# The last element's rows reach the second layer's first slot by a product with ones and zeros, and the dummy products behind the second attention go

## The diff under test

For the last element alone:

- The attention output goes through transposes, division and projection in two halves (`half_tokens`, `half_turn`, `half_project`), the first of them inside the pipeline of heads; the last two groups of heads write to another bank.
- Its rows are transposed for the routing before they are normalised. The logits come from `rstd * (x @ w - mean * sum(w)) + b`, with the sums of `w` worked out earlier (`wless`).
- VectorE works out the positions (`place_last`) and compares them with the numbers 0 to 139, so that `into` is a 112 x 140 matrix of ones and zeros.
- The first slot without the last element's rows is loaded early; a product with a shifted unit matrix puts it into a bank as columns (`first_columns`), and a product of the last element's rows with `into` is added to the same bank (`last_columns`). Two copies take it to the expert's input.
- The scatter is still made; slot 1 waits for it, and the first slot is loaded again for its token numbers and weights.
- All `keep_clock` calls behind the second attention go.

In the first layer the order of some steps changes: expert weights are loaded one element earlier, the empty slots of layer two are written later, and the gate's steps (`gate_norm`, `gate_turn`, `gate_logits`) and the route scatter stand elsewhere in the loop over the elements. In the second layer the second slot's transposes move between the two halves of the first slot's down products.

```diff
@@ sync
-                elif b > 1:
-                    load_expert(0, b - 2, b - 2)
+                elif b < 3:
+                    load_expert(0, b - 1, b - 1)
+            sp.wait_ge(S["o_ps"], 6)
             empty_slots(1)
...
-            load_slots(1)
+            sp.wait_ge(R[1]["put0"], 16 * (1 + B))
+            sp.wait_ge(R[1]["put1"], 16 * (1 + B - 2))
+            sp.dma_start(xtok[0][0:HALF[1]].rearrange("p g d -> p (g d)"), slots[1][:, 0]).then_inc(S["early_in"], 16)
+            sp.wait_ge(R[1]["put1"], 16 * (1 + B))
+            load_tokens(1, 1, 1)
+            sp.wait_ge(F[1]["xT_ps"], 1)
+            load_tokens(1, 0, 0)
             load_slots_rest(1)
@@ tensor
+            def first_columns():
+
+                n, m = CAPS[1], HALF[1]
+                pe.wait_ge(S["early_in"], 16)
+                pe.wait_ge(S["consts_made"], 6)
+                for c in range(DC):
+                    for g in range(2):
+                        mm(bank[c][:, 0:n], xtok[0][0:m, g, c * P:(c + 1) * P], shift[:, (1 - g) * m:(1 - g) * m + n],
+                           start=(g == 0), stop=False)
+
+            def last_columns():
+
+                n = CAPS[1]
+                pe.wait_ge(S["made"], 4)
+                for c in range(DC):
+                    last = mm(bank[c][:, 0:n], xrow[0][1][:, c * P:(c + 1) * P], into, start=False, stop=True)
+                last.then_inc(F[1]["xT_ps"], 1)
...
             def choice_turn(b, u):
-                pe.wait_ge(LN[3]["xn"], nth(3, b))
-                turn(bank[7][:, 0:D], xrow[0][u]).then_inc(R[1]["xT_ps"], 1)
+                if b == LAST:
+                    pe.wait_ge(S["x3"], B)
+                    turn(bank[7][:, 0:D], x[:, b]).then_inc(R[1]["xT_ps"], 1)
+                else:
+                    pe.wait_ge(LN[3]["xn"], nth(3, b))
+                    turn(bank[7][:, 0:D], xrow[0][u]).then_inc(R[1]["xT_ps"], 1)
...
+                    if b == LAST:
+                        if i == 12:
+                            half_tokens(0)
+                        if i == 15:
+                            half_turn(0)
+                        if i == 17:
+                            half_project(0)
...
-            keep_clock(2)
-            out_tokens(B - 1, 1)
-            pe.wait_ge(S["h_rinv"], B)
-            keep_clock(1, 5)
-            out_turn(B - 1, 1)
-            keep_clock(2, 5)
-            out_project(B - 1, 1)
-            keep_clock(12, 5)
-            choice_turn(B - 1, 1)
-            keep_clock(2, 5)
-            choice_logits(B - 1, 1)
-            keep_clock(10, 5)
-            choice_ranks(B - 1, 1)
-            keep_clock(34, 5)
+            half_tokens(1)
+            half_turn(1)
+            half_project(1)
+            choice_turn(LAST, 1)
+            choice_logits(LAST, 1)
+            choice_ranks(LAST, 1)
+            first_columns()
+            last_columns()
             experts(1)
@@ vector
+            def choose_raw():
+
+                dve.wait_ge(R[1]["g_ps"], B)
+                dve.wait_ge(LN[3]["rstd"], nth(3, LAST))
+                dve.wait_ge(R[1]["put1"], (B // 2 - 1) * 32 + 16)
+                link(v.scalar_tensor_tensor(raw[:], wless[:], lmv[3][:, 1, 0:1], bank[3][0:T, GATE2:GATE2 + NE],
+                                            ALU.mult, ALU.add))
+                hop(v.scalar_tensor_tensor(logit[:], raw[:], rstd[3][:, 1:2], gate_b[:, 1], ALU.mult, ALU.add))
+
+            def place_last():
+
+                dve.wait_ge(R[1]["row"], B - 1)
+                hopped(LAST, 7)
+                v.scalar_tensor_tensor(ra[:], topi[:, 0:2], float(CAPS[1]), rs[:], ALU.mult, ALU.add)
+                link(v.tensor_scalar(keep[:], rs[:], float(CAPS[1]), FAR, ALU.is_ge, ALU.mult))
+                v.tensor_tensor(pos[1][:], ra[:], keep[:], ALU.add).then_inc(R[1]["row"], 1)
+                link(v.tensor_tensor(pos_l[:], ra[:], keep[:], ALU.add))
+                link(v.tensor_scalar(into, rank_f, pos_l[:, 0:1], None, ALU.is_equal))
+                v.scalar_tensor_tensor(into, rank_f, pos_l[:, 1:2], into, ALU.is_equal, ALU.add).then_inc(S["made"], 1)
...
             def slot_tokens(k, s, u):
                 dve.wait_ge(F[k]["xT_ps"], s + 1)
-                v.tensor_copy(flat(xsT[k][u]), bank[0][:, 0:DC * CAPS[k]]).then_inc(F[k]["xT_sb"], 1)
+                if k and isinstance(s, int) and s == 0:
+                    v.tensor_copy(xsT[1][0][:, 0], bank[0][:, 0:CAPS[1]])
+                    v.tensor_copy(xsT[1][0][:, 1], bank[1][:, 0:CAPS[1]]).then_inc(F[1]["xT_sb"], 1)
+                    dve.wait_ge(F[1]["x_in0"], 16)
+                else:
+                    v.tensor_copy(flat(xsT[k][u]), bank[0][:, 0:DC * CAPS[k]]).then_inc(F[k]["xT_sb"], 1)
...
+            half_out(1)
+            out_add(LAST, 1, B // 2 - 1)
+            choose_raw()
+            choose_best(LAST)
+            choose_index(LAST)
+            choose_hot(LAST)
+            choice_norm(LAST, 1, B // 2 - 1)
+            choose_share(LAST)
+            place_ranks(LAST)
+            place_sum(LAST)
+            place_last()
             slot_tokens(1, 0, 0)
```

More of the change, by code:

```diff
@@ L156, in build_program @@
         ytok = [xpair[u][0:HIGH].rearrange("p u d -> p (u d)")[:, 0:2 * D].rearrange("p (g d) -> p g d", g=2) for u in range(2)]
+        rank_i = kf[0][0:T, 0, 0:CAPS[1]].bitcast(i32).rearrange("p (g r) -> p g r", g=2)
+        rank_f = kf[0][0:T, 1, 0:CAPS[1]]
+        into = kf[1][0:T, 0, 0:CAPS[1]]
+        shift = kf[1][0:HALF[1], 1, 0:3 * HALF[1]]
+        pos_l = sb("pos_last", [T, 2])
         logits = sb("logits", [T, 2, NE])
@@ L179, in build_program @@
         wsum = sb("wsum", [T, 1])
+        wless = sb("gate_less", [T, NE])
+        raw = sb("gate_raw", [T, NE])
         seen16 = sb("seen16", [T, NE], bf16)
@@ L200, in build_program @@
             "v_ps", "v_sb", "k_ps", "part_h", "part_r", "part_m", "part_l", "k_saved0", "k_saved1", "q_saved0", "q_saved1", "q_half",
-            "bo_ps", "bo_sb", "h_s", "h_max", "h_sT", "h_exp", "h_av", "h_out", "m_step", "m_parts", "m_ps", "m_sb",
-            "stack_in00", "stack_in01", "stack_in10", "stack_in11", "x2", "pick_made", "strips_clear",
+            "early_in", "bo_ps", "bo_sb", "h_s", "h_max", "h_sT", "h_exp", "h_av", "h_out", "m_step", "m_parts", "m_ps", "m_sb",
+            "stack_in00", "stack_in01", "stack_in10", "stack_in11", "x2", "strips_clear",
             "h_outT", "h_rinv", "h_o", "e_oT", "e_oTs", "e_y", "x3", "q_xT", "q_xTs", "q_ps", "xo",
@@ L277, in build_program @@
         GATE2, RANK2 = 480, 488
+        LAST = B - 1
         def nth(k, b):
@@ L560, in place_weight @@
                 for c in range(2):
-                    pool.tensor_tensor(xrow[c][u][:, D + 1:D + 2], wexp[:, c:c + 1], rb[:, 0:1], ALU.mult)
+                    last = pool.tensor_tensor(xrow[c][u][:, D + 1:D + 2], wexp[:, c:c + 1], rb[:, 0:1], ALU.mult)
+                if b == LAST:
+                    last.then_inc(R[1]["place"], 1)
             def place_row(b, u):
@@ L612, in _ @@
                     rsqrt(1, b - 1)
[L613 to L616, removed]
                 if b == 4:
@@ L623, in _ @@
                     scatter_route(b // 2 - 2)
+                if b + 3 < B:
+                    rsqrt(0, b + 3)
+                if b + 2 < B:
+                    tokens_bias(b + 2)
             rsqrt(1, B - 1)
@@ L669, in _, with ranks_row @@
                 rsqrt(2, b)
+            def ranks_row():
+                pool.wait_ge(S["part_l"], PARTS)
+                pool.iota(rank_i, pattern=[[1, 2], [2, HALF[1]]], base=0, channel_multiplier=0)
+                step(pool.memset(shift, 0.0))
+                pool.tensor_copy(shift[:, HALF[1]:2 * HALF[1]], ident[0:HALF[1], 0:HALF[1]]).then_inc(S["consts_made"], 1)
             def out_bias(half):
@@ L684, in _ @@
                 if b == 0:
-                    for n in range(B - 2, B):
-                        rsqrt(2, n)
+                    for m in range(B - 2, B):
+                        rsqrt(2, m)
                     out_bias(1)
@@ L693, in _ @@
                     max_parts(b + 1, 0)
+                if b == 4:
+                    ranks_row()
                 if late:
@@ L699, in _ @@
             rsqrt(3, B - 1)
[L700 to L703, removed]
+            place_hot(LAST)
+            place_weight(LAST, 1)
+            pool.wait_ge(R[1]["place"], 4 * LAST + 2)
+            pool.wait_ge(R[1]["row2"], B)
+            pool.wait_ge(S["early_in"], 16)
+            scatter(LAST, 1)
             pool.wait_ge(R[1]["saved"], 16 * B)
@@ L861, in _ @@
                     probs_turn(b)
+                    if b > 1:
+                        gate_logits(b - 2)
                     if b + 1 < B:
@@ L868, in _ @@
                     tokens_turn(b + 2)
+                project(b)
                 if b:
                     gate_turn(b - 1)
[L871 to L875, removed]
+            gate_ranks(2)
+            gate_logits(B - 2)
```

(96 more changed lines are left out.)

## The program it belongs to

```python
x = x + _L1_xattn_ref(_layernorm(x, axis=-1), ctx_1024, ...)   # 16 heads, 375 keys, projection Wo
x = x + _L1_ffn_ref(_layernorm(x, axis=-1), ...)

# inside _L1_ffn_ref, S = 896 tokens, C = int(1.25 * S / 8) = 140
logits = xf @ gate_w + gate_b
topk_p, topk_i = jax.lax.top_k(jax.nn.softmax(logits, axis=1), 2)
rank = jnp.cumsum(mask.astype(jnp.int32), axis=0)
slot = jnp.where(mask & (rank <= C), rank - 1, C)
...
xin = x_pad[idx]                     # (8 experts, C rows, 256)
h = jax.nn.relu(jnp.einsum('ecd,edh->ech', xin, w1) + b1[:, None, :])
out = jnp.einsum('ech,ehd->ecd', h, w2) + b2[:, None, :]
out = out * jnp.where(valid, tok_w, 0.0)[:, :, None]
```

## Where the time went without the edit

| | before |
|---|---|
| time, median of 3 runs | 424.47 us (424.46 to 427.24) |
| the profiled execution's own time | 423.68 us |
| its span in the profile | 421.9 us |
| TensorE (PE) busy | 384.4 us, 91% |
| VectorE (DVE) busy | 184.3 us, 44% |
| ScalarE (ACT) busy | 178.2 us, 42% |
| GpSimd (POOL) busy | 134.3 us, 32% |
| share of the chain that ended last | PE 73%, DVE 8%, DMA 6%, POOL 4% |

### Profiler output for the unedited kernel

The page is one execution under the profiler, slowest core; times in us unless marked ns, Lnnn a source line. Parts: engine busy times, 40 slices in busy tenths (PEclk is TensorE's granted clock), DMA queues, the critical chain, the costliest instruction groups (busy, mean ns, idle before and its releaser), DMA issues.

```text
span 421.9 us, 8787 instructions
## 1 busy us (share of the span) xinstructions
PE 384.4 (91%) x3289; PEld 325.7 (77%) x3289; DVE 184.3 (44%) x594; ACT 178.2 (42%) x487; POOL 134.3 (32%) x310
## 2 busy tenths in 40 slices
PE   6998699999999999968799999999998979999990
PEld 3766565899999998745687788788875669999990
DVE  4357337641122221358886686768652101112100
ACT  1433223633434333334575566656563013344330
POOL 3643434001111111122521544453354402323432
PEclk9999879999999999989999999999999969999996
DMA  7989501556596999344399976796300016898811
GB/s 261 376 293 381 207 22 35 169 203 208 192 262 217 275 255 205 83 109 143 87 319 227 237 169 162 193 245 151 80 16 3 12 41 227 297 277 293 250 20 14
DMA packets 34314, 76.11 MB, mean 180 GB/s; under 512 B 10899, under 2 KB 22429, under 8 KB 30046
## 3 DMA queue, kind: packets, MB, share of 16 engines
q1 hardware_dynamic: 30398, 70.42, 56.1%
q0 software_dynamic: 3712, 4.73, 4.8%
q10 hardware_dynamic: 160, 0.37, 0.3%
HBM read 61.81 MB, written 14.93 MB: 182 GB/s over the span
## 4 chain that ended last, share of the span: by engine, by line
PE 73%; DVE 8%; DMA 6%; POOL 4%; issue 3%; ACT 3%; SPq 1%; POOLq 0%; DVEq 0%; ACTq 0%
PE bank L917 17%; PE bank L927 16%; PE bank L1058 4%; PE bank L1091 4%; PE bank L796 4%; PE bank L1076 4%; PE bank L1079 4%; PE bank L776 3%; PE bank L718 3%; DMA slot_tokens<-xpair,pos 2%; PE bank L817 2%; PE bank L1109 2%; PE bank L945 2%; DVE head_max L1845 2%; PE bank L842 2%
## 5 line engine op out<-in xcount | busy, mean ns | idle before, releaser
L917 PE MATMUL bank<-queries_rest,w 128*128 128x168 f32 (+1 forms) x512 | 74.8, 302 | 0.6 <-DVE queries_rest L1665 0.6
L917 PEld LDWEIGHTS bank<-queries_rest,w 128*128 128x128 f32 x512 | 71.2, 197 | 1.0 <-issue 1.0
L1420 ACT ACTIVATE probsT<-bank 125x336 f32<-125x336 f32 x128 | 56.5, 450 | 34.5 <-PE bank L1079 32.8
L1845 DVE TENSOR_REDUCE head_max<-bank 112x1 f32<-112x375 f32 x128 | 65.9, 540 | 9.2 <-PE bank L1058 8.8
L927 PE MATMUL bank<-query_split,w 128*128 128x168 f32 (+1 forms) x512 | 69.9, 295 | 0.0
L927 PEld LDWEIGHTS bank<-query_split,w 128*128 128x128 f32 x512 | 68.2, 190 | 2.0
L1335 ACT ACTIVATE query_split<-bank,small 128x168 f32<-128x168 f32 (+1 forms) x128 | 42.9, 386 | 41.4 <-PE bank L917 41.0
L1677 DVE TENSOR_SCALAR xpair<-bank,slot_meta 84x256 f32<-84x256 f32 (+1 forms) x32 | 13.9, 475 | 90.7 <-PE bank L945 90.7
L1058 PE MATMUL bank<-key_stack,query_stack 128*112 128x375 bf16 x128 | 42.5, 339 | 3.7 <-DVE head_max L1845 2.5
L1079 PEld LDWEIGHTS bank<-query_stack,key_stack 128*125 128x125 bf16 x384 | 42.1, 137 | 2.7
L530 POOL DMA_INDIRECT expert_rows<-xpair,slot_ids x16 | 15.1, 941 | 84.5 <-DVE xpair L1677 82.1
(11 more groups left out here) (196 smaller groups left out, 556.5 us busy)
## 6 DMA issues: line engine op xcount, KB each, us to landing
w<-in_L_up SPq DMA_DIRECT2D x16, 1024.0 KB, 5.5
w<-in_L_down SPq DMA_DIRECT2D x16, 1024.0 KB, 6.1
key_stack<-key_parts SPq DMA_DIRECT2D x32, 281.2 KB, 5.1
key_parts<-key_split SPq DMA_DIRECT2D x8, 562.5 KB, 8.7
ctx<-in_ctx_rows SPq DMA_DIRECT2D x8, 384.0 KB, 6.2
key_stack<-key_parts SPq DMA_DIRECT2D x16, 187.5 KB, 5.0
query_stack<-query_parts SPq DMA_DIRECT2D x32, 84.0 KB, 4.3
ctxT<-in_ctx_cols SPq DMA_DIRECT2D x1, 1500.0 KB, 15.1
```

The source lines that it names most:

```text
L917: last = mm(bank[1 + q][:, r * CAPS[k]:(r + 1) * CAPS[k]], w1[u][:, c, f * P:(f + 1) * P], xsT[k][u][:, c, :], start=(c == 0), stop=(c == 1))
L1420: nc.scalar.activation(probsT[i % (2 * QUAD)][:], bank[4 + i % 2][0:KP, 0:KT * T], ACT.Exp, scale=1.0 / HD ** 0.5).then_inc(S["h_exp"], 1)
L1845: v.tensor_reduce(hmax[g][:, j:j + 1], bank[score_bank(b * NH + h)][0:T, 0:KL], axis=AX.X, op=ALU.max).then_inc(S["h_max"], 1)
```

## On the chip

Faster: a run takes 3.2% less time than it did.

The changed kernel takes 409.2 us (median of 4 runs, 408.58 to 409.86) against 424.47 us before (median of 4 runs, 419.06 to 427.24), 15.3 us less. The ratio is 0.9682, with a 95% interval from 0.9591 to 0.9773, that is 9.6 to 17.4 us of 424.47 us.

What follows compares the result with a forecast made beforehand. No engine was taken as full; a serial hand-over of 19.9 us in a 421.9 us span bounds the kernel. Savings of 10.1 us less 1 us for the clock, first layer nothing, net 9.1 us: 415.3 us, range 411.5 to 419.

Steps and rivals of the forecast that it cites:

- the reordered routing of the first layer: First layer: the changed order of its routing steps was counted as no gain, with 1.5 us of doubt either way.
- The hand-over in the second layer: Second layer, attention output copy to first up product, 19.9 us: three pieces together were to save 10.1 us.
- short products at half clock: Tail behind the last attention: without dummy products its short products run at half clock, taking back 1 us.
- output projected in halves: Attention output copy to the addition, 4.1 us: moving part of the work ahead was to save 1.6 us.
- logits from raw rows: Addition to end of rank sum, 6.5 us: transposes beside the layer norm were to save 1.8 us.
- product for scatter and load: Rank sum to first up product, 9.3 us: replacement steps of 2.6 us were to save 6.7 us.
- the price of the clock: Second layer's up products: at a grant of 0.50 they take 6.76 us, already paid before and expected again.
- The rival: Clock stays 0.50 far into the first slot, earlier loads delay layer one: some 427 us; slower by over 1% 0.04.

## Review

### Why the prediction was wrong

The direction was right and the time was not: 415.3 us with a range from 411.5 us were forecast, and 409.2 us were measured. The forecast was a gain of 9.1 us; the gain was 15.3 us.

**The main cause of the outcome.** The largest part is that the second layer's first expert slot gets the last batch element's rows by a product with a matrix of ones and zeros, instead of by scatter to HBM, landing and load: with the first slot loaded from HBM again the changed kernel takes 415.08 us, 5.9 us more. The second largest is in the first layer, and it was counted as nothing: the kernel before with only the new order of the first layer takes 418.57 us beside 423.38 us, 4.8 us less. The whole of the second layer's part is 9.4 us, from there to 409.20 us. The two add up to 14.2 us; the 1.1 us up to 15.3 us is what the kernel before's medians of 424.47 and 423.38 us differ by.

**The step that failed: "the reordered routing of the first layer I count as nothing, with 1.5 us of doubt".** The forecast gave no row for this term. It measured 4.8 us, and 5.1 us in the traces (the first layer's expert products begin at 74.83 us instead of 79.94 us). Two things together made a wait in the kernel before. The first route scatter (the transfer that sends the first layer's rows to their expert slots) landed late, in 4.96 us, shortly behind writes of about 1 MB of empty slots for layer two; and the gate's normalisation, which needs the scatter's buffer, stood on VectorE ahead of the reciprocal of the next element's softmax sum. So VectorE waited 3.55 us, TensorE worked 2.56 of 5 us, and its granted clock dropped to 0.52 in the 5 us that follow. The change works on both, and the runs show that either is nearly enough. With the empty slots alone written later (one added wait) the landing takes 2.61 us, and the kernel takes 419.19 us beside 423.13 us. With the old DMA issues in the changed kernel VectorE still waits 2.49 us, now behind the work that TensorE needs, and the kernel takes 409.73 us beside 409.20 us. (There GpSimd's new order is in as well. The gate's order put alone into the kernel before gives 1 to 4.6 us in eight of twelve executions; the other four took 427.28 to 433.57 us, and why stays open.) In the changed kernel itself both are at work: the scatter lands at 48.12 us instead of 50.15 us, and the wait for it, 0.33 us, stands behind the next element's work. That other DMAs lengthen the landing fits what the Trainium skill says in "DMA: Bandwidth & Descriptors", section "Queues, rings and completion order": each DMA engine serves the queues that have work for it in turn, a packet at a time. The trace agrees so far as the landing falls when the other queue's work is moved; it does not show the turns themselves.

This could have been read before the change: a wait of 3.55 us ended by the scatter, and a low clock in the same stretch of the page, stood in the trace of the kernel before, and the next route scatter of the same trace landed in 2.57 us. The forecast looked only at the stretch that the change was named after.

**The hand-over in the second layer was right as a sum.** The hand-over is the stretch from the copy of the last attention output to the first up product (the first of the expert's 32 products with its up weights). It was priced at 10.1 us, less 1 us for short products at half clock; the kernel with the first layer's order alone (418.57 us) and the changed kernel (409.20 us) are 9.4 us apart. By piece, from the traces before and after, which give 9.0 us; only the third piece has a run of its own (the 5.9 us above), the first two are shown by the traces alone:

| piece | estimated | measured |
|---|---|---|
| output projected in halves (copy of the attention output to the addition) | 1.6 us | 4.1 - 2.9 = 1.2 us |
| logits from raw rows (the addition to the end of the rank sum) | 1.8 us | 6.5 - 4.6 = 1.9 us |
| product for scatter and load (rank sum to the first up product) | 6.7 us | 9.3 - 3.4 = 5.9 us |

The first term was sized 0.4 us too large and the third 0.8 us. What takes the place of the scatter was estimated at 2.6 us and takes 3.4 us, with the products at half clock: the product that places the slot loaded early ends only at 325.5 us, after the matrix of ones and zeros is ready (325.2 us), and the product of the last rows takes 1.25 us more. So the 1 us that the forecast took back for the clock is largely in this piece. One reading behind the term was off: the scatter's landing and the load (2.07 and 2.49 us) are not most of the 9.3 us but just under half; the rest is GpSimd's steps and the scatter's issue ahead of them (3.3 us) and transposes and a copy behind (1.4 us).

**Most of the price of the clock lies in the up products.** They were expected to take 6.76 us again and took 6.12 us, which is 0.6 us of the gain in the traces; the short products of the hand-over were expected to cost 1 us more. With dummy products put back between the steps the kernel takes 406.54 us, so going without them costs 2.7 us. Most of that is in the up products: 4.05 us with the clock held at 1.00, 6.12 us without; their start moves by only 0.2 us. The prediction called their price "paid already". It was paid in the profile of the kernel before, but not in every execution with the old hand-over and its dummies: of five other profiles with these, three have up products of 5.60 to 5.72 us and two of 4.05 us.

**The rival** (a low clock far into the first slot together with earlier weight loads that delay layer one, 427 us) had its first half come true: the granted clock is 0.50 to 0.65 from 320 to 332 us, through the end of the hand-over and most of the up products. Its second half did not happen: the kernel before with only the first layer's DMA issues moved (weights earlier, empty slots later) gained 4.3 us.

### What to carry to other kernels

When a change touches a second stretch, look for the longest wait there in the trace before counting it as nothing; a wait for a DMA that is far longer than the same DMA takes elsewhere points to what else is in flight. Either the other transfers can be moved, or the wait can be put behind the work that the busiest engine needs next; here one of the two was nearly enough. Where the rows that a stage needs are still on the chip, a product with a matrix of ones and zeros can place them, so that a scatter to HBM and a load need no longer end before the stage begins. And an idle TensorE cost twice here, so price the work behind the idle time at the lower clock as well.

### What the runs showed of the hardware

The second transfer of the first layer's first route scatter, always of the same size and issued at 44.0 to 45.6 us, landed in 2.6 us where only the first layer's DMA issues, or only the empty slots, were moved; in 4.1 to 4.2 us with the whole new order of the first layer; and in 4.9 to 6.2 us with the empty slots written ahead of it. In the four traces of the last kind it was issued at 44.04 to 45.58 us and landed at 50.15 to 50.54 us whatever its issue: just after the DMA engines' share of busy time had fallen, from 0.87 to 1.05 between 47 and 48 us to 0.06 to 0.19 between 49 and 50 us. Why it takes 4.1 us and not 2.6 us in the changed kernel is not shown.

Runs of the kernel before ranged from 419.06 to 427.77 us, those of the changed kernel from 408.58 to 409.86 us. Two things differ between the profiles behind the first layer. The landing of `expert_rows`, between 167 and 175 us, took 2.4 us in the profiles before and after, 4.01 us in that of the kernel with the first layer's order alone, and 3.38 to 4.57 us in three others made from the kernel before. And the up products behind the hand-over took 4.05 to 6.76 us in six profiles of the old hand-over. What decides either is not shown.
